# A 1-core four-layer attention and expert kernel: the first attention with both its norms inside its steps, loads reordered, and a rewritten dispatch

**Trace summary.** How to read it: one execution, slowest core, us unless ns; L and a number is a source line. 1 busy time by engine, 2 the same in 40 slices (tenths; PEclk the granted TensorE clock), 3 DMA queues, 4 the chain that set the end, 5 groups by cost and what they waited for, 6 DMA issues and landing times. The chain is left out here.

```text
span 1792.5 us, 31733 instructions
## 1 busy us (share of the span) xinstructions
PE 1500.7 (84%) x11282; PEld 1309.9 (73%) x11282; DVE 837.9 (47%) x2340; ACT 526.2 (29%) x1298; POOL 414.7 (23%) x603
## 2 busy tenths in 40 slices
PE   2589996659996999999998389999999978985675
PEld 2356664558995788888887389999999976874564
DVE  4466663402222666666665511111111126875996
ACT  1133332112221554444543011111111112334553
POOL 2011010023322433444322000010000025640222
PEclk9699998579998999999999589999999999997888
DMA  4675520188141000000000162342347151100000
GB/s 103 109 107 84 80 37 1 47 280 290 61 129 39 18 2 19 19 19 14 6 8 13 56 233 103 110 164 98 107 151 276 52 153 53 60 13 1 12 12 24
DMA packets 94490, 141.81 MB, mean 79 GB/s; under 512 B 9952, under 2 KB 76896, under 8 KB 94256
## 3 DMA queue, kind: packets, MB, share of 16 engines
q1 hardware_dynamic: 76608, 106.31, 19.7%
q0 software_dynamic: 8848, 26.00, 6.5%
q10 hardware_dynamic: 8928, 8.13, 1.3%
HBM read 113.14 MB, written 14.42 MB: 71 GB/s over the span
## 5 line engine op out<-in xcount | busy, mean ns | idle before, releaser
L1502 PEld LDWEIGHTS f_ph<-f_xgT,f_w 128*128 128x128 f32 x3232 | 374.3, 194 | 29.8 <-issue 25.6
L1502 PE MATMUL f_ph<-f_xgT,f_w 128*128 128x128 f32 x3232 | 376.3, 277 | 23.2 <-DMA f_w<-in_f_w 21.2
L1512 PE MATMUL f_py<-f_w,f_hT 128*128 128x256 f32 x992 | 224.5, 379 | 0.0
L1512 PEld LDWEIGHTS f_py<-f_w,f_hT 128*128 128x128 f32 x992 | 183.5, 190 | 22.7 <-issue 0.2
L1472 POOL DMA_INDIRECT f_xg<-normed_x,order x62 | 59.5, 959 | 581.7 <-PE f_px L1491 480.1
L1576 DVE TENSOR_TENSOR f_hT<-f_ph,f_gate_o 128x512 f32<-128x512 f32 x78 | 53.9, 691 | 267.7 <-ACT f_gate_o L1538 267.7
L936 ACT ACTIVATE a_work<-a_ps,a_bias 128x128 f32<-128x128 f32 (+1 forms) x256 | 104.1, 419 | 171.7 <-issue 86.7
L1136 POOL TENSOR_TENSOR a_work<-a_work,a_recip 128x256 f32<-128x256 f32 (+1 forms) x128 | 103.2, 828 | 147.1 <-DVE a_recip L1055 146.0
L1538 ACT ACTIVATE f_gate_o<-f_ph 128x512 f32<-128x512 f32 x78 | 46.6, 597 | 295.2 <-PE f_ph L1502 295.1
L549 DVE CUSTOM_DVE_ANT_0 a_shut_s<-a_ps,a_neg 128x256 f32<-128x256 f32 x256 | 93.3, 420 | 45.3 <-PE a_ps L328 44.8
L488 ACT ACTIVATE a_pT<-a_ps 128x1024 f32<-128x1024 f32 x64 | 65.5, 1024 | 120.9 <-PE a_ps L328 120.9
(11 more groups left out here) (342 smaller groups left out, 2897.0 us busy)
## 6 DMA issues: line engine op xcount, KB each, us to landing
f_w<-in_f_w SPq DMA_DIRECT2D x70, 1024.0 KB, 7.4
sorted_y<-f_yg ACTq DMA_DIRECT2D x62, 128.0 KB, 1.7
a_qs<-a_part SPq DMA_DIRECT2D x48, 128.0 KB, 4.6
a_ks<-a_part POOLq DMA_DIRECT2D x48, 128.0 KB, 7.4
x<-in_x SPq DMA_DIRECT2D x1, 2048.0 KB, 9.3
a_ctxT<-in_ctxT SPq DMA_DIRECT2D x8, 256.0 KB, 10.7
a_mask<-in_mask SPq DMA_DIRECT2D x8, 256.0 KB, 9.0
a_maskT<-in_maskT SPq DMA_DIRECT2D x8, 256.0 KB, 9.8
```

Of the source, the lines that this page charges most:

```text
L1502: mm = pe.matmul(ph[:, q, n, f * P:(f + 1) * P], w[:, s, k, (q * FQ + f) * P:(q * FQ + f + 1) * P], xgT[:, s, k, :], start=(k == 0), stop= ...
L1512: mm = pe.matmul(py[:, s, 0:D], hT[:, s, f, :], w2[:, s, f, :], start=(f == 0), stop=(f == FT - 1))
```

**Old kernel.**

| | before |
|---|---|
| time, median of 3 | 1794.24 us (1791.37 to 1795.37) |
| the profiled execution: time, span | 1794.38 us, 1792.5 us |
| TensorE (PE) matmul busy | 1500.7 us (84%) |
| VectorE (DVE) busy | 837.9 us (47%) |
| ScalarE (ACT) busy | 526.2 us (29%) |
| GpSimd (POOL) busy | 414.7 us (23%) |
| mean granted TensorE clock | 0.921 of full speed |
| first 40th of the span: PE, DVE, ACT | tenths 2, 4, 1 |

**Task.**

```python
def _layernorm(x, axis=-1, eps=1e-05):
    m = jnp.mean(x, axis=axis, keepdims=True)
    v = jnp.var(x, axis=axis, keepdims=True)
    return (x - m) / jnp.sqrt(v + eps)

    def _L0_xattn_ref(q, k, v, Wq, bq, Wk, bk, Wv, bv, Wo, bo, mask):   # H = 16, B, S, D = 8, 256, 256
        qh = (q @ Wq.T + bq).reshape(B, S, H, dk).transpose(0, 2, 1, 3)
        kh = (k @ Wk.T + bk).reshape(B, S, H, dk).transpose(0, 2, 1, 3)
        vh = (v @ Wv.T + bv).reshape(B, S, H, dk).transpose(0, 2, 1, 3)
        scores = jnp.einsum('bhqd,bhkd->bhqk', qh, kh) / jnp.sqrt(jnp.float32(dk))
        scores = jnp.where(mask[:, None, :, :] == 0, jnp.float32(NEG), scores)
        attn = jax.nn.softmax(scores, axis=-1)
        ctx = jnp.einsum('bhqk,bhkd->bhqd', attn, vh)
        concat = ctx.transpose(0, 2, 1, 3).reshape(B, S, D)
        return concat @ Wo.T + bo

    def _L0_ffn_ref(x, router_W, router_b, W1, b1, W2, b2):             # N_EXPERTS = 8, D_FF = 1024
        logits = jnp.einsum('bsd,de->bse', x.astype(jnp.float32), router_W) + router_b
        probs = jax.nn.softmax(logits, axis=-1)
        top1 = jnp.argmax(probs, axis=-1)
        mask = jax.nn.one_hot(top1, N_EXPERTS, dtype=x.dtype)
        gates = mask * probs.astype(x.dtype)
        h = jax.nn.relu(jnp.einsum('bsd,edf->besf', x, W1) + b1[:, None, :])
        y = jnp.einsum('besf,efd->besd', h, W2) + b2[:, None, :]
        out = jnp.einsum('bse,besd->bsd', gates, y)
        return out
```

**Modification.** Three things are changed together.

First, both norms and the router's logits move into `attention0`. Its steps begin one batch earlier and end one batch and a few steps later. In step 2 of batch i the rows of batch i+3 are normalised and transposed (statistics in step 0), in steps 2 to 4 those of batch i-2 are normalised again, transposed, and multiplied with the router's weights. The square root moves from ScalarE to GpSimd (`pow` with -0.5 and one Newton step). x is loaded batch by batch, the first projections' operands are issued from ScalarE's queue at the very start, the other constants are loaded in the middle of the attention, and the stage of loads ahead of everything is gone.

Second, `dispatch` is shorter: the prefix sums by doubling become two scans, the table of experts is made before the positions (one expert per token) or between the two halves of the one-hot matrices (two), and the one-hot products are BF16, with the token's number in two parts.

Third, the first two tiles' expert weights, and the biases, are loaded by SyncE inside `dispatch` as soon as the table is made, where before each `expert_tiles` loaded them after it had begun.

```diff
-def layer_norm(nc, top, tag, x, xt, ident, first=None, router=None):
...
-def attention0(nc, top, x, xt, io, consts):
+def attention0(nc, top, x, xt, io, consts, router, load_consts, make_consts):
...
-        steps = range(-2 * U, B * U + 6)
+        steps = range(-3 * U, B * U + U + 5)
...
+            def load_x(b):
+                if b >= 2:
+                    sp.wait_ge(x_in[b % 2], 16 * (b // 2))
+                sp.dma_start(x[:, b * TB:(b + 1) * TB, :], io["x"][b].rearrange("(t p) d -> p t d", p=P)).then_inc(x_in[b % 2], 16)
+
+            def store(b):
+                sp.wait_ge(norm1, TB * (b + 1))
+                sp.dma_start(xs.rearrange("(n p) d -> p n d", p=P)[:, b * TB:(b + 1) * TB, :], xn1[:, :, :]
+                             ).then_inc(stored, 16)
+
+            sp.dma_start(consts["ident"][:, :], io["ident"]).then_inc(ident_in, 16)
+            load_x(0)
             load_mask(0)
-            for i in range(-2, B):
+            load_x(1)
+            sp.dma_start(wv[:, :, :], io["a0_wv"].rearrange("k p n -> p k n")).then_inc(v_in, 16)
+            sp.dma_start(bv[:, :], io["a0_bv"]).then_inc(v_in, 16)
+            sp.dma_start(wo[:, :, :], io["a0_wo"].rearrange("k p n -> p k n")).then_inc(out_in, 16)
+            for i in range(-2, B + 2):
                 if is_batch(i + 2):
                     stack(i + 2)
-                if i == -2:
-                    sp.dma_start(wv[:, :, :], io["a0_wv"].rearrange("k p n -> p k n")).then_inc(v_in, 16)
-                    sp.dma_start(bv[:, :], io["a0_bv"]).then_inc(v_in, 16)
-                    load_ctx(1)
-                    sp.dma_start(wo[:, :, :], io["a0_wo"].rearrange("k p n -> p k n")).then_inc(out_in, 16)
+                if is_batch(i + 4):
+                    load_x(i + 4)
                 if is_batch(i + 3):
                     load_mask(i + 3)
                 if is_batch(i + 3) and i + 3 >= 2:
                     load_ctx(i + 3)
+                if i == 0:
+                    load_consts(sp, consts_in)
+                if is_batch(i - 2):
+                    store(i - 2)
                 if is_batch(i + 1):
                     shift_rows(i + 1)
+            sp.wait_ge(stored, 16 * B)
...
             def queries(b):
                 if b == 0:
                     pe.wait_ge(qk_in, 16 * 3)
+                pe.wait_ge(out0, b + 1)
...
+                if n == NG // 2:
+                    pe.wait_ge(out0, min(b + 4, B))
+                    if b >= 2:
+                        pe.wait_ge(logits_out, b - 1)
...
+            def turn_rows(b, xn, normed, done):
+
+                for t in range(TB):
+                    pe.wait_ge(normed, TB * b + t + 1)
+                    for n in range(DK):
+                        mm = pe.transpose(ps[:, OB + 1, n * S + t * P:n * S + (t + 1) * P], xn[:, t, n * P:(n + 1) * P],
+                                          consts["ident"][:, :])
+                mm.then_inc(done, 1)
+
+            def route(b):
+                pe.wait_ge(out1, b + 1)
+                for t in range(TB):
+                    for n in range(DK):
+                        row = b * S + t * P
+                        mm = pe.matmul(ps[:, OB + 1, t * E:(t + 1) * E], xt[:, n, row:row + P], rw[:, n, :],
+                                       start=(n == 0), stop=(n == DK - 1))
+                mm.then_inc(routed, 1)
...
+                if u == 2 and is_batch(i + 3):
+                    if i == -3:
+                        pe.wait_ge(ident_in, 16)
+                    if i >= 1:
+                        pe.wait_ge(recip_done, i)
+                    if i >= 3:
+                        pe.wait_ge(logits_out, i - 2)
+                    turn_rows(i + 3, xn0, norm0, turned0)
                 if u == 3 and is_batch(i - 1):
                     spread_sums(i - 1)
+                if u == 3 and is_batch(i - 2):
+                    pe.wait_ge(out0, min(i + 4, B))
+                    pe.wait_ge(recip_done, min(i, B))
+                    if i >= 3:
+                        pe.wait_ge(logits_out, i - 2)
+                    turn_rows(i - 2, xn1, norm1, turned1)
+                if u == 4 and is_batch(i - 2):
+                    if i == 2:
+                        pe.wait_ge(consts_in, consts["loads"])
+                    route(i - 2)
...
+            step = chained(pool, root_chain)
+
+            def root(b, mv, stats_done, rstd, normed, done):
+
+                pool.wait_ge(stats_done, b + 1)
+                if b >= 1:
+                    pool.wait_ge(normed, TB * b)
+                step(pool.tensor_scalar(ve[:, :], mv[:, :, 1], 1.0, EPS, ALU.mult, ALU.add))
+                step(pool.tensor_tensor(guess[:, :], ve[:, :], half[:, :], ALU.pow))
+                step(pool.tensor_tensor(square[:, :], guess[:, :], guess[:, :], ALU.mult))
+                step(pool.tensor_tensor(ve[:, :], square[:, :], ve[:, :], ALU.mult))
+                step(pool.tensor_scalar(ve[:, :], ve[:, :], -0.5, 1.5, ALU.mult, ALU.add))
+                pool.tensor_tensor(rstd[:, :], guess[:, :], ve[:, :], ALU.mult).then_inc(done, 1)
+                pool.wait_ge(done, b + 1)
+
+            for i in range(-3, B + 2):
+                if is_batch(i + 3):
+                    root(i + 3, mv0, stats0, rstd0, norm0, root0)
+                if i == -3:
+                    pool.memset(ks[:, :, :, :].bitcast(F32), 1.0).then_inc(set_done, 1)
+                    pool.wait_ge(set_done, 1)
                 if is_batch(i - 1):
                     widen(i - 1)
                 if is_batch(i + 2):
                     stack(i + 2)
+                if is_batch(i - 1):
+                    root(i - 1, mv1, stats1, rstd1, norm1, root1)
...
+            act.dma_start(bqk[:, :, :], io["a0_bqk"]).then_inc(qk_in, 16)
+            act.dma_start(wq[:, :, :], io["a0_wq"].rearrange("k p n -> p k n")).then_inc(qk_in, 16)
+            act.dma_start(ctxT[:, 0, :, :], io["ctxT"][0].rearrange("(k p) s -> p k s", p=P)).then_inc(ctx_in[0], 16)
+            act.dma_start(wk[:, :, :], io["a0_wk"].rearrange("k p n -> p k n")).then_inc(qk_in, 16)
+            act.dma_start(ctxT[:, 1, :, :], io["ctxT"][1].rearrange("(k p) s -> p k s", p=P)).then_inc(ctx_in[1], 16)
+
+            def rows_turned(b, ready, done):
+                act.wait_ge(ready, b + 1)
+                act.activation(xt[:, :, b * S:(b + 1) * S], ps[:, OB + 1, :].rearrange("p (k s) -> p k s", k=DK), ACT.Copy
+                               ).then_inc(done, 1)
+
+            def keep_logits(b):
+                act.wait_ge(routed, b + 1)
+                act.activation(logits[:, b * TB:(b + 1) * TB, :],
+                               ps[:, OB + 1, 0:TB * E].rearrange("p (t e) -> p t e", t=TB), ACT.Copy).then_inc(logits_out, 1)
...
+                if u == 2 and is_batch(i + 3):
+                    rows_turned(i + 3, turned0, out0)
+                if u == 3 and is_batch(i - 2):
+                    rows_turned(i - 2, turned1, out1)
+                if u == 4 and is_batch(i - 2):
+                    keep_logits(i - 2)
...
+            def statistics(b, st, mv, root_done, done):
+
+                for t in range(TB):
+                    dve.bn_stats(st[:, t, :], x[:, b * TB + t, :]).then_inc(parts_done, 1)
+                count[0] += TB
+                dve.wait_ge(parts_done, count[0])
+                if b >= 1:
+                    dve.wait_ge(root_done, b)
+                for t in range(TB):
+                    ins = dve.bn_aggr(mv[:, t, :], st[:, t, :])
+                ins.then_inc(done, 1)
+
+            def normalise_rows(b, mv, rstd, root_done, turned, xn, done):
+                dve.wait_ge(root_done, b + 1)
+                if b >= 1:
+                    dve.wait_ge(turned, b)
+                for t in range(TB):
+                    dve.tensor_scalar(xn[:, t, :], x[:, b * TB + t, :], mv[:, t, 0:1], rstd[:, t:t + 1],
+                                      ALU.subtract, ALU.mult).then_inc(done, 1)
...
+                if u == 0 and is_batch(i + 3):
+                    dve.wait_ge(x_in[(i + 3) % 2], 16 * ((i + 3) // 2 + 1))
+                    statistics(i + 3, st0, mv0, root0, stats0)
+                if i == -3 and u == 0:
+                    dve.wait_ge(ident_in, 16)
+                    make_consts(dve, consts_made, False)
+                    dve.wait_ge(consts_made, 2)
+                if i == 1 and u == 4:
+                    dve.wait_ge(consts_in, consts["loads"])
+                    make_consts(dve, consts_made, True)
+                if u == 2 and is_batch(i + 3):
+                    normalise_rows(i + 3, mv0, rstd0, root0, turned0, xn0, norm0)
+                if i == -3 and u == 2:
+                    dve.memset(V[:, :, :, :, :], 0.0).then_inc(ones_set, 1)
+                    dve.wait_ge(ones_set, 1)
+                    dve.memset(V[:, :, :, :, D0:D0 + 1].rearrange("p s t h w -> p (s t) h w"), 1.0).then_inc(ones_set, 1)
+                if u == 2 and is_batch(i - 2):
```

(169 more changed lines are left out.)

244 lines of the change are left out of this document (76 added, 168 removed).

**Estimate beforehand.** Latency of loads, small VectorE operations and transfers was taken to bound four stretches, and TensorE the attention's steps between them. Terms: -26 - 21 - 16 - 14 + 18 = -59, so 1735 us from 1794, range 1714 to 1756.

**Outcome.** Faster: a run takes 2.5% less time than it did.

| | before | after |
|---|---|---|
| time, median | 1794.80 us (4 runs, 1791.37 to 1797.50) | 1749.54 us (4 runs, 1747.47 to 1752.61) |
| ratio to before | | 0.975, 95% interval 0.9728 to 0.9773 |
| the profiled execution: time, span | 1794.38 us, 1792.5 us | 1752.61 us, 1750.7 us |

The account below looks back on a forecast made before the run.

Parts of the forecast that it names:

- The second norm: Behind the attention, 28.9 us: only the last batch's statistics, root, transposes and logits stay, about 8 us; 21 us less.
- The start: Up to the first scores: first projection at 12 us, stacking a little under 22 us, scores near 29; 26 us less.
- The first dispatch: First layer's experts: products wait until 372.37 us for biases; early table, scans and early loads make it about 16 us less.
- The second dispatch: Second layer's experts: 13.84 us of one-hot products and the weights' wait until 1035.37 us shrink alike; 14 us less.
- The steps: Attention: added transposes, logit products and VectorE work, with a step 2 wait of 2 us per batch; 18 us more overall.
- the slack that the forecast leant on: Attention's steps: TensorE, busy for 195.78 of 228 us, has 32 us of slack for the added work, but runs in order.
- The forecast's way to the other side: Attention: every batch pays the full chain, about 10 us for each of eight, 80 against 77 saved: 1798 us; slower 0.04.

**Why the prediction was right in direction and range, and where its terms missed.**

The forecast was 1735 us in a range of 1714 to 1756, faster, from four savings (26, 21, 16 and 14 us) and one loss (18 us). Measured: 1749.54 us. The direction and the range hold; the gain is 45.3 us where 59 were forecast. Only one of the five terms came out at its size. The others missed by 4 to 8 us, and that the first dispatch gave 4.4 us more than forecast hides a part of what the rest fell short: the total is closer than the terms are.

**The main cause of the gain.** Three stretches in which TensorE stood mostly idle behind chains of small steps and loads became shorter: the start by 18.3 us, the second norm by 21.2 us, and the way to the first expert product by 20.4 us in the first layer and 8.8 in the second. The attention's steps took 22.1 us of it back. These are differences between two profiled executions. With the second norm as a stage of its own again the kernel took 1761.8 us, and with the first weights loaded behind the dispatch 1763.4 us, against 1749.5.

**The second norm (21 us forecast): right.** From the last residual to the gates it takes 8.8 us where it took 29.9. Put back alone it cost 12.2 us net, as the steps are 5.8 us shorter without it, and the end behind them 3.8 us shorter in the profiled executions.

**The start (26 us forecast, 18.3 measured): mis-sized, in part by its own sum.** The forecast put the first projection at 12 us and "a little less than the 22 us of before" from there to the first scores. That makes about 33, or 22 us less than before, and not the "near 29" that the 26 us come from. Of the rest, the step that failed was the projection. It came at 15.7, because VectorE's first normalise stood for 5.63 us beside GpSimd's fill of the stacked keys. With that fill moved ahead of everything the normalise took 0.73 us, the projection came at 11.65 us, and the kernel took 1744.7 us, 4.8 less. The second part took 21.0 us, a little less than before as forecast. The stacking of the keys did gain from the loads having landed: from its issue to the scores it took 12.0 us, where it took 15.0. But it was issued 9.0 us behind the projection, where it was 6.9, as the next batch's statistics on VectorE and its roots on GpSimd now stand ahead of it; no run puts them behind it. The Trainium skill (SBUF — State Buffer, "Who interferes with whom") says that VectorE's `tensor_scalar` can run in a two-port mode that takes the port pair it shares with GpSimd, and that of the two engines the later one is then fully blocked. By that rule, the trace agrees: the normalise, 0.05 us later, ended 0.5 us behind the fill. In which mode it ran no row tells, and its speed speaks rather against that mode: 0.37 us for a tile of 256 elements a partition, where a `tensor_scalar` of the mask took 0.42 us for 512. So the block is shown, by the run without the overlap, and its mechanism is open. The same section says that a VectorE instruction with at most one SBUF input outside the two-port modes doesn't contend. For a fill that agrees with the trace: in the kernel before, VectorE's own fill of V ran in 2.62 us beside that same GpSimd fill, and took 2.62 us as well in the changed kernel with GpSimd free. If the normalise, with its one tensor input and two values per partition, ran outside those modes, the trace goes against that sentence, and the measurement decides.

**The first dispatch (16 us forecast, 20.4 measured): mis-sized to the low side.** The forecast took the first products to start when the biases had landed, at 372.4 us. They started at 379.8, when the expert's weights had landed too. Taking that wait away was the larger part of the gain: loading the first weights behind the dispatch again cost 13.5 us there, and the shorter chain brought the other 6.9.

**The second dispatch (14 us forecast, 8.8 measured): mis-sized.** The shorter chain brought 8.4 of the 8.8 us, from the counts to the gather order (17.6 us against 26.0), and the way from the order to the first product 0.4. The forecast credited it with the early weights as well. There the table was made between the two halves of the one-hot matrices, the loads were issued 2.3 us ahead of the order, and loading them behind the dispatch instead made no difference (13.2 us from order to first product, against 13.3). They even held it up: SyncE was still issuing loads when the order was done, and the first gather was issued 5.4 us behind it. With the table made early in this dispatch too, it was issued 1.9 us behind, and the first product came 5.1 us sooner after the order.

**The steps (18 us forecast as loss, 22.1 measured in the steps): the mechanism was right, the size was not.** The forecast said that TensorE, in order, would wait in step 2 for a normalise that VectorE makes behind that step's maximum, 2 us per batch. The wait is there, five times in eight batches: once 1.7 us and four times 2.1. What the forecast left out is what the idle time can do to the work behind it: in one batch the granted clock was 0.60 for the 4.3 us behind 2.1 us of idle, and the step took 6.56 us where it took 3.39. It does not always do so. Behind the fifth wait, also of 2.1 us, the clock stayed at 1.00 and the step took 5.04 us, and with the weights loaded late two of four such waits passed so; which wait is followed by the lower clock is open. With the normalise one step earlier the clock in that step stayed at 1.00, the wait fell to 0.9 us, TensorE's busy time in the steps fell from 203.2 to 196.2 us for the same instructions, and the kernel took 1733.2 us, 16.4 less. So the steps are 13.5 us shorter without the long wait, 6.5 of it idle time and 7.0 the same work at a higher clock; 1.1 us of the latter lie in a batch without such a wait and may be chance. The other 8.6 us stay with the normalise moved: TensorE is busy for 11.9 us more than before the change (196.2 against 184.3) and idle for 3.2 us less. So the slack that the forecast leant on took up 3.2 us. The 32 us that it counted began ahead of the first exponential; from the first to the last TensorE was idle for 21.0 us before the change. The waits for VectorE's maxima fell from 13.0 to 7.7 us, and 3.7 us of waits for the normalise are still there. The Trainium skill (TensorE: Matmul & The Clock Gate, Part 1) says that the full rate is what activity earns and not the default state; the trace agrees as far as the rate fell behind four of the five waits and rose again with the work behind them, and not behind the fifth.

**The forecast's way to the other side**, in which every batch pays the whole chain of maximum, normalise, transpose, eviction and logits in series (80 us lost against 77 saved), sums to 1797 us and not to its 1798. It did not come: the steps took 22.1 us more.

**What stays open.** In the profiled execution of the changed kernel the end behind the last exponential took 17.9 us at a granted clock of 0.62, and in the kernel before 13.9 at 0.75. With the same work there, and an edit elsewhere, it took 12.5 us at a clock of 1.00 in three kernels and 14.7 at 0.77 in a fourth. So the 4.1 us by which the changed kernel's end is longer in the comparison of the two traces are not a cost of the change that is shown, and why the clock comes out lower in some executions is open. Whether the first norm is worth streaming at all was not tried as a kernel. With the second norm apart the steps took 221.6 us against 205.3 before, so an estimate of its cost there is 16.3 us, of which moving its normalise would win back up to 13.5, as it did with both norms in the steps.

**What to carry to other kernels.**

Work that moves from a stage of its own into the steps of a busy in-order engine should find its input made one step earlier: a wait there is paid as idle time, and often again as a lower clock on the work behind it. Issue a stage's first weights as soon as their address is known, but so early that the issuing engine is done before the stage's own result is, or the issuing itself holds the stage open (3.5 us here). Place long GpSimd fills where VectorE has nothing to do.

**What the runs showed of the hardware that was not expected.**

- A GpSimd fill (128 x 6144 f32, 5.22 us) held a VectorE `tensor_scalar` that started 0.05 us later until it ended: two tiles took 5.63 us, and 0.73 us with the fill elsewhere.
- An idle time of 2.1 us on TensorE, at clock 1.00, was followed by 4.3 us with a mean clock of 0.60 in one batch, and by a clock of 1.00 in another of the same execution. With the wait cut to 0.92 us the clock of the same work was 1.00.
- Four comparisons of 128 x 512 on VectorE took 4.58 us beside a product of GpSimd's of 3.42 us, and 2.48 us later without one.
- Issuing a load of 1 MB took SyncE 0.40 us when few were under way, 1.4 to 2.0 us for some of the later ones of a row, and in one kernel 7.11 us for the last of a row of six (four of 1 MB and two of biases) that was issued beside the first gathers.
